# Edge sum with SyncE's loop unrolled to seven groups of eight steps, and VectorE's marks made two steps at a time

## The edit

SyncE's loop is written out seven times (13 iterations of 56 steps); each of the seven parts still reads its eight group numbers. The increment of `sp_turn` ahead of each load is gone. VectorE makes the marks of two steps in one comparison of 128x1280, which waits for both steps' `rel_e`; behind it come the additions of the two steps. The order before was mark, addition, mark, addition.

```diff
+    TURNS = 7
+    assert ESTEPS % (EB * TURNS) == 0
@@ VectorE, in the loop of eight steps
                         if h % 2 == 0:
                             dve.wait_ge(e_hot[h // 2], i + 1)
-                        dve.wait_ge(e_rel[h], i + 1)
-                        marks = V.tensor_tensor(mark_e[:, h, :, :].rearrange("p j (c u) -> p j c u", u=2),
-                                                lane16[:, 0:P].rearrange("p (c u) -> p c u", u=2).unsqueeze(1)
-                                                .to_broadcast([P, EG, P // 2, 2]),
-                                                rel_e[:, h, :, :].unsqueeze(2).to_broadcast([P, EG, P // 2, 2]),
-                                                ALU.is_equal)
-                        if h % 2:
-                            marks.then_inc(e_mark[h // 2], 1)
+                            dve.wait_ge(e_rel[h], i + 1)
+                            dve.wait_ge(e_rel[h + 1], i + 1)
+                            pair = 2 * EG
+                            V.tensor_tensor(mark_e[:, h:h + 2, :, :].rearrange("p s j (c u) -> p (s j) c u", u=2),
+                                            lane16[:, 0:P].rearrange("p (c u) -> p c u", u=2).unsqueeze(1)
+                                            .to_broadcast([P, pair, P // 2, 2]),
+                                            rel_e[:, h:h + 2, :, :].rearrange("p s j u -> p (s j) u").unsqueeze(2)
+                                            .to_broadcast([P, pair, P // 2, 2]),
+                                            ALU.is_equal).then_inc(e_mark[h // 2], 1)
                         b = (h - LAG) % EB
                         dve.wait_ge(e_mm[b], i + (2 if h >= LAG else 1))
                         dve.wait_ge(e_add, i * EB + (h + EB))
@@ SyncE
-                    with sp.Fori(0, ESTEPS // EB) as i:
-                        grp = load(ENG.SP, i * EB, EB, GROUPS - 1)
-                        for h in range(EB):
-                            sp.wait_ge(e_mm[h], i + 1)
-                            sp.sem_inc(sp_turn, 1)
-                            sp.dma_start(feats[:, h, :], ea[bass.ds(grp[h], 1), :, :].rearrange("g p c -> (g p) c"))\
-                              .then_inc(e_in[h], 16)
+                    with sp.Fori(0, ESTEPS // (EB * TURNS)) as i:
+                        for turn in range(TURNS):
+                            grp = load(ENG.SP, i * (EB * TURNS) + turn * EB, EB, GROUPS - 1)
+                            for h in range(EB):
+                                sp.wait_ge(e_mm[h], i * TURNS + (turn + 1))
+                                sp.dma_start(feats[:, h, :], ea[bass.ds(grp[h], 1), :, :].rearrange("g p c -> (g p) c"))\
+                                  .then_inc(e_in[h], 16)
```

## What the kernel has to compute

```python
# round 0: mean of neighbours, dense layer, residual, layer norm
agg  = segment_sum(x[src], dst, n);  deg = segment_sum(ones, dst, n)
h    = relu(concat([x, agg / max(deg, 1)]) @ W_fc + b_fc) + x @ W_res + b_res
x1   = layernorm(x + h)
# rounds 1 and 2: general convolution, with the edges' attributes
conv = lambda x: segment_sum(x[src] @ Wm + bm + edge_attr @ We + be, dst, n) + x @ Ws + bs
out  = layernorm(x1 + conv2(relu(conv1(x1))))
```

## Where the time went without the edit

| what | value |
|---|---|
| time, median of 3 (lowest, highest) | 3789.41 us (3774.15, 3790.08) |
| profiled execution, its own time | 3790.91 us |
| its span | 3789.1 us, granted clock 0.962 |
| busy over the span: PE, DVE, ACT, POOL | 85%, 62%, 43%, 53% |
| 1600 to 2150 us (550 us): PE, DVE, ACT, POOL busy | 422, 405, 394, 183 us |
| same stretch: DMA share, rate, granted clock | 0.66, 193 GB/s, 1.00 |
| chain of waits in the edge sum, 1540 to 2220 us | SPq L1504 41.4%, issue 21.6%, SPq L432 21.5% |
| reading eight group numbers on SyncE (L432) | 1.66 us an iteration |
| mark L879, 128x640 f16, mean | 0.488 us |
| comparison of round 0 (L766, largest form 128x1568 f16), longest | 1.023 us |
| addition L890, 128x128 f32, mean | 0.284 us |
| f16 to f32 copy L1374, 128x1280, mean | 1.263 us |
| idle gap of DVE between dependent additions L758, a stretch of five | 0.20 to 0.42 us |

### Profiler output for the unedited kernel

The page is one execution under the profiler, slowest core; times in us unless marked ns, Lnnn a source line. Parts: engine busy times, 40 slices in busy tenths (PEclk is TensorE's granted clock), DMA queues, the critical chain, the costliest instruction groups (busy, mean ns, idle before and its releaser), DMA issues.

```text
span 3789.1 us, 116490 instructions
## 1 busy us (share of the span) xinstructions
PE 3228.0 (85%) x39555; PEld 3011.6 (79%) x39555; DVE 2345.2 (62%) x5336; ACT 1637.0 (43%) x2148; POOL 2017.6 (53%) x2298
## 2 busy tenths in 40 slices
PE   0238999999999999677777797999999979999994
PEld 0227988888888888566666686999999879999993
DVE  7569998888888888577777744333333333333335
ACT  0132678879999999577777733000000210000000
POOL 7631334446666666333333315666666677667662
PEclk9869999999999999899999968999999999999997
DMA  2561445556666666566666617999999789999994
GB/s 90 100 60 48 180 186 222 207 201 251 236 254 242 241 255 234 170 193 193 193 193 193 193 46 240 401 402 402 403 402 402 294 306 402 403 402 402 402 403 166
DMA packets 321181, 967.62 MB, mean 255 GB/s; under 512 B 145354, under 2 KB 238546, under 8 KB 262190
## 3 DMA queue, kind: packets, MB, share of 16 engines
q1 hardware_dynamic: 274338, 893.02, 64.2%
q0 software_dynamic: 46784, 73.84, 6.9%
HBM read 700.07 MB, written 269.81 MB: 256 GB/s over the span
## 4 chain that ended last, share of the span: by engine, by line
PE 62%; SPq 12%; issue 8%; DVE 8%; POOL 5%; DMA 3%; DVEq 1%; ACT 0%; POOLq 0%; ACTq 0%
PE ps L1061 45%; PE ps L1084 11%; SPq L1504 7%; DVE union L766 5%; SPq L432 4%; PE ps L1053 3%; POOL abuf L1171 2%; PE ps L1021 1%; POOL union L1171 1%; PE ps L975 1%; PE ps L1140 1%; DMA x_tab<-abuf 1%; POOL acc L1159 0%; DMA abuf<-x_pad 0%; DMA early<-in_dst_dram 0%
## 5 line engine op out<-in xcount | busy, mean ns | idle before, releaser
L1224 POOL DMA_INDIRECT msg<-y_tab,idx x1368 | 1542.1, 1127 | 1032.3 <-ACT idx L1335 654.9
L1061 PE MATMUL ps<-union,abuf 128*128 128x192 bf16 x14896 | 1265.2, 247 | 14.4 <-DVEq L743 10.3
L1061 PEld LDWEIGHTS ps<-union,abuf 128*128 128x128 f16 x14896 | 1228.2, 98 | 20.1 <-issue 10.6
L1356 ACT ACTIVATE abuf<-ps 128x784 f16<-128x784 f32 x1216 | 1001.2, 823 | 237.2 <-PE ps L1084 209.3
L766 DVE TENSOR_TENSOR union<-lane,union 128x1568 f16<-128x1568 f16 (+3 forms) x1440 | 950.6, 712 | 30.6 <-PE ps L1084 27.5
L1061 PE MATMUL ps<-early,abuf 128*128 128x195 bf16 x7546 | 853.4, 249 | 0.0
L1061 PEld LDWEIGHTS ps<-early,abuf 128*128 128x128 f16 x7546 | 677.2, 99 | 100.9
L1084 PE MATMUL ps<-union 128*128 128x392 f16 (+2 forms) x4288 | 688.8, 288 | 51.9 <-DVE union L766 50.7
L1131 PE MATMUL ps<-union 128*64 128x128 f32 x7280 | 474.8, 279 | 149.2 <-DVE abuf L890 84.9
L1335 ACT ACTIVATE idx<-src_g 128x6 int32 (+1 forms) x228 | 46.5, 205 | 1283.1 <-PE ps L1053 1281.6
L1131 PEld LDWEIGHTS ps<-union 128*64 128x64 f32 x7280 | 419.6, 137 | 204.5 <-DVE abuf L890 173.7
(11 more groups left out here) (230 smaller groups left out, 1298.8 us busy)
## 6 DMA issues: line engine op xcount, KB each, us to landing
abuf<-a_dram SPq DMA_DIRECT2D x304, 1568.0 KB
a_dram<-abuf SPq DMA_DIRECT2D x76, 3136.0 KB
union<-in_edge_attr_dram SPq DMA_DIRECT2D x728, 160.0 KB, 2.4
msg<-y_tab,idx POOLq DMA_INDIRECT x1368
y_tab<-union SPq DMA_DIRECT2D x28, 336.0 KB, 3.0
y_tab<-early SPq DMA_DIRECT2D x7, 682.5 KB, 19.3
abuf<-x_pad SPq DMA_DIRECT2D x7, 448.0 KB, 6.0
abuf<-x_pad SPq DMA_DIRECT2D x14, 224.0 KB, 2.9
```

What stands on the lines that cost most here:

```text
L1061: last = nc.tensor.matmul(ps[:, bank, 0:3 * width_of[r]], abuf[:, buffer, hi * P:(hi + 1) * P], ycols[r][:, hi, :], start=hi == 0, stop=hi ...
L1224: pool.indirect_dma_start(msg[:, s, 0:3 * width_of[r]], None, y_tab[r], bass.IndirectOffsetOnAxis(ap=idx[:, s:s + 1], axis=0)).then_inc(ga ...
L1356: A.activation(abuf[:, j, :].rearrange("p (h w d) -> p w h d", w=WPB, d=WD) [:, w:w + 2, :, :], ps[:, w % 4:w % 4 + 2, 0:WIN].rearrange("p ...
```

## Timing with the edit

The edit cost 0.58% of the run time.

| what | before | after |
|---|---|---|
| time, median of 16 (lowest, highest) | 3789.41 us (3773.57, 3811.57) | 3808.68 us (3795.29, 3820.72) |
| ratio, 95% interval | | 1.0058 (1.0038 to 1.0079) |
| profiled execution, its own time | 3790.91 us | 3798.41 us |
| its span | 3789.1 us | 3796.6 us |
| edge sum, from the start of its first matmul to that of its last | 614.4 us | 618.7 us |

The change made the kernel slower by 0.6%, 19 us by the medians. The profiled executions differ by only 7.5 us. Single executions of either kernel lie in groups about 16 us apart: before, 5 of 16 near 3775 us, 10 near 3790 us and one at 3812 us; after, 8 near 3800 us and 8 near 3817 us. What divides them is how many of two stages behind the loop run at half clock; the part on why the prediction was wrong tells it.

A forecast was written before the change was run, and what follows sets the result against it. The prediction took the bound to pass from SyncE to VectorE: 4 x 1.49 + 0.8 = 6.75 us an iteration, taken as 6.7 us, 0.1 us less, about 9 us in all. It forecast 3780 us, between 3752 and 3806 us.

The forecast's parts named there:

- SyncE bounds the edge sum: Edge sum before: SyncE's sequencer needs 6.8 us an iteration of eight loads, 617 us over 91 iterations.
- its new loop would need 5.9 us: SyncE's written-out loop: period falls to about 5.9 us, gaining 80 us if nothing else held.
- VectorE comes next: Edge sum: VectorE, needing 5.6 us an iteration in the old order, becomes the bound at nearly the same period.
- a pair costs 1.49 us instead of 1.2 us: VectorE, joined mark and two additions: 0.74 + 0.55 + 0.20 us, the second addition's wait no longer hidden.
- The joined mark's extra 0.33 us: VectorE: the joined mark needs about 0.33 us more than a single one, estimated from two measured sizes.
- Reading the block numbers adds 0.8 us an iteration: VectorE: the read adds 0.8 us, from 1.00 us addition to mark against the usual 0.20 us.
- 4 pairs and the reading give 6.75 us: VectorE's new iteration: 4 x 1.49 + 0.8 us, taken as 6.7 us, 0.1 us less an iteration, about 9 us in all.
- The loop's saving is the kernel's saving: Whole kernel: the edge sum's gain of about 9 us is the gain in all, without a term for later stages.
- The slow side that the prediction named: VectorE: gaps of 0.35 us and a longer wait ahead of the mark give 7.0 us an iteration, 3810 us.

## Afterwards

### Why the prediction was wrong

The main cause: VectorE's new order, two additions behind each other, lifts its own period in the edge sum's loop from about 5.6 us (worked out from the timeline before: eight steps of 0.60 us and 0.8 us for reading block numbers) to 6.82 us an iteration. So it takes back, and a little more, all that SyncE's written-out loop gave. With SyncE's loop alone the kernel took 3713.93 us, 2.1% less than before; with the marks' part alone it took 3805.91 us, 0.4% more than before; with both 3808.68 us. On top comes TensorE's clock in the stage behind the loop, about 15 us by the medians.

- *SyncE bounds the edge sum, 6.8 us an iteration, and its new loop would need 5.9 us.* Right in mechanism, and a little too low. Alone it ran at 6.05 us an iteration, and the edge sum fell from 614.4 to 550.4 us, by 64 us where 80 us had been reckoned. The other 15 us of the 79 us by which this kernel was faster fit the clock of the stages behind the loop, which both ran at full clock in its profile; the prediction has no term for them.
- *VectorE comes next, as the second addition of a pair has no mark behind which to hide its wait; a pair costs 1.49 us instead of 1.2 us.* Right. Three pairs in a row took 1.52, 1.42 and 1.51 us. Turning only the order of the same single instructions to mark, mark, addition, addition cost 91 us in the loop (641.0 against 550.4 us). The joined mark's extra 0.33 us was right as well (0.820 against 0.488 us), though the two figures under it, 640 columns in 0.488 us and 1568 in 1.02 us, give 0.37 us. The Trainium skill, "VectorE: DVE Perf Modes", Rules for kernel authors, says of chained operations to minimise their count and not the semaphores; this trace does not agree where other work can stand between two dependent ones. Three instructions a pair with one exposed wait took 1.42 to 1.52 us, four with every wait hidden took 1.2 us.
- *Reading the block numbers adds 0.8 us an iteration.* Too small, and the first step that failed. In the old order the last addition stands ready behind a mark, and the sequencer is already past it when it starts: the load of the numbers began 0.28 us after that start. In the new order the addition is held by the one before it, and the load began 0.41 us after its start. 1.16 us passed from that addition to the next mark, 0.96 us more than the usual 0.20 us. Over 91 iterations the missing 0.16 us is 15 us.
- *4 pairs and the reading give 6.75 us, taken as 6.7 us against 6.8 us: 9 us gained.* Most of the gain is rounding: the terms give 6.76 us, and SyncE's period was 6.78 us, which is 2 us over 91 iterations. The reading cost 15 us more and the pairs, 1.47 us on average, 9 us less; so the edge sum became 4 us longer (618.7 against 614.4 us), with a period of 6.82 us.
- *The loop's saving is the kernel's saving; the stages behind it are put at nothing.* This step failed most in size. VectorE, now the bound, had four of its last six additions unfinished when TensorE was done (before: two), and TensorE paused 1.97 us ahead of the next stage in place of 0.82 us. That stage, the fold, is 98 f32 matmuls in a row. The granted clock fell from 1.00 to 0.50 (2.4 to 1.2 GHz) 1 us into the fold, which took 41 us in place of 22 us. That the pause does it was shown both ways. With TensorE kept at work through it the fold took 22 us and the median was 3794.45 us, 14 us less than with the pause, though about 4 us of it are the added work. With a pause of 1.94 us put into the kernel before, the fold took 40 us; the median rose by 6.7 us and the mean by 14.2 us. In the seven profiled kernels the fold was slow behind every pause of 1.94 us or more (four) and at full speed behind 0.98 us or less (three). Of the 40 timed executions of the four kernels with the long pause none had a mean granted clock above 0.965; with the short one or none, 5 of 22 of the kernel before, all 4 with SyncE's loop alone and 6 of 12 with TensorE kept at work had 0.968 or more.
- The clock is not only lost but moved. Before, the dense layer behind the fold had the half clock in the profile; after a slow fold it has it in some executions only, and is then some 16 us longer. The changed kernel shows one of the two stages slow near 3800 us, and near 3817 us very likely both: the mean granted clock of the executions is 0.964 in the one group and 0.957 in the other. The kernel before with the pause put in, profiled with one stage slow, had 0.964; the kernel with the marks' part alone, profiled with both slow, had 0.958. Of the 7.5 us between the profiled executions before and after, 18.9 us come in with the fold, 16.1 us go out behind it, and most of the rest is the loop's 4.3 us. Why the dense layer is spared in one execution and not in another is open.
- The Trainium skill, "TensorE: Matmul & The Clock Gate", HAM oscillation, describes how a wait between bursts of matmuls makes the next burst run cold. The trace agrees that the burst behind the wait is the one that suffers, 41 us against 22 us. It differs in two things, and the measurement decides: the clock was still at 1.00 when the fold began, and the wait was 1.97 us, where the transfers waited for on that page take about 3 to 5 us.

The range (3752 to 3806 us) missed by 3 us, and the direction was wrong. Of the 29 us between 3780 and 3808.68 us the loop makes 13 us (9 us gained against 4 us lost) and the stages behind it most of the rest. The slow side that the prediction named, gaps of 0.35 us between additions and 7.0 us an iteration, was not what happened: the gaps were 0.19 and 0.29 us. That its 3810 us lies next to the measured time is chance.

### What to carry to other kernels

Two dependent operations on one engine want independent work between them; merging that work into fewer instructions saves its fixed costs and exposes the wait, so count the pair as a whole, with the register work that stands behind a held instruction. A change made of two parts should be timed in parts: here the one worth 2.1% was hidden by the other. Work out a small difference from unrounded terms: 7 of the 9 us forecast were rounding. And look at the seams: which engine ends a stage last decides how long TensorE pauses, and a pause of 2 us cost 19 us in the next stage, of which the stage behind it gave 16 us back in some executions. Where executions fall in groups, look at the groups and the mean beside the median.

### What the runs showed of the hardware

- A loop of 56 loads written out on SyncE showed no cost of its own: readings of eight group numbers still took 1.65 to 1.68 us, and a load was issued every 0.52 us.
- In four profiles a pause of 1.94 to 1.97 us in TensorE's work was followed by half clock for the fold, 40 us and more with matmuls back to back. The clock of the changed kernel was back at 1.00 only at about 2241 us, 48 us after it fell, though TensorE was busy throughout the fold.
- GpSimd's small subtractions (128x10) took 0.303 us on average in the loop before and 0.204 us in the changed one, with the same count and shape. In the loop before, 270 of the 728 took over 0.25 us; each of these began while a mark was running on VectorE and ended 0.06 us after that mark. The other 458 took 0.23 us at most. In the changed loop 2 of 728 began so, and with two single marks ahead of two additions 4 of 728, so it is the moment and not the size of the mark. Four of them beside the mark that begins at 1804.19 us and the one at 1804.79 us took 1.30 us, two between marks 0.36 us (kernel before; start us, us):

```profile
1801.68 0.36 POOL L1244 TENSOR_TENSOR rel_e<-early,base_e 128x10 f16 x2 [1.74 <-DVE union L879]
...
1804.19 0.49 DVE L879 TENSOR_TENSOR union<-lane,rel_e 128x640 f16<-128x640 f16 x1
1804.21 1.30 POOL L1244 TENSOR_TENSOR rel_e<-early,base_e 128x10 f16 x4 [2.17 <-DVE union L879]
```

  They were never on the chain, so the time did not change by it.
